# Layer 2's attention: scores on 64-row halves, the next batch's projections between the head steps

### Which function is being tuned?

```python
    def _L2_xattn_ref(query, key, value, Wq, bq, Wk, bk, Wv, bv, Wo, bo, ln_gamma, ln_beta):
...
        residual = query
        q = (query @ Wq + bq).reshape(b, sq, N_HEAD, KEY_DIM)
        k = (key @ Wk + bk).reshape(b, key.shape[1], N_HEAD, KEY_DIM)
        v = (value @ Wv + bv).reshape(b, value.shape[1], N_HEAD, VALUE_DIM)
        scores = jnp.einsum('bqhd,bkhd->bhqk', q, k) / TEMP
        attn = jax.nn.softmax(scores, axis=-1)
        out = jnp.einsum('bhqk,bkhd->bqhd', attn, v).reshape(b, sq, N_HEAD * VALUE_DIM)
        out = out @ Wo + bo + residual
        mu = jnp.mean(out, axis=-1, keepdims=True)
        var = jnp.var(out, axis=-1, keepdims=True)
        return (out - mu) * jax.lax.rsqrt(var + EPS) * ln_gamma + ln_beta
...
    x = x + jnp.tanh(g_xattn[2]) * _L2_xattn_ref(_layernorm(x, axis=-1), ctx_1024, ctx_1024, L2_xattn_Wq, L2_xattn_bq, L2_xattn_Wk, L2_xattn_bk, L2_xattn_Wv, L2_xattn_bv, L2_xattn_Wo, L2_xattn_bo, L2_xattn_ln_gamma, L2_xattn_ln_beta)
```

### What does the change do?

- Keys and queries are held once, not zero-padded, and double-buffered; the values too, in another buffer. The scores of two heads are issued together at each even step, from rows 0 to 63 into bank 0 and from rows 64 to 127 into bank 1.
- The twelve projection pieces ("fills": 4 of keys, 4 of values, 4 of queries) of the next batch are issued between the head steps of the current one, through banks 6 and 5. VectorE empties the values and half of the keys and queries, ScalarE the other half.
- Probabilities times values has bank 4 alone; the spread and the output projection share bank 7. The output projection of the batch before is issued in two halves at steps 5 and 6. The last two heads and the last group of a batch are finished within the first steps of the next one. The steps of the closing layer norm move from steps 0 to 11 to steps 7 to 15.
- The weights of the keys are loaded first, and batch 0's keys are projected ahead of the transposes of the normalized x.

The diff, cut to its core:

```diff
         Wqkv = arena[:, 0:6144].rearrange("p (w c n) -> p w c n", w=3, c=DC)
         Wo2 = arena[:, 6144:8192].rearrange("p (c n) -> p c n", c=8)
-        Q2 = arena[:, 8192:10240].rearrange("p (m t) -> p m t", m=8)
-
-        K2 = arena[:, 10240:14336].rearrange("p (r m t) -> p r m t", r=2, m=8)
-        V2 = arena[:, 14336:16384].rearrange("p (t n) -> p t n", t=TPB)
+        K2 = arena[:, 8192:12288].rearrange("p (r m t) -> p r m t", r=2, m=8)
+        Q2 = arena[:, 12288:16384].rearrange("p (r m t) -> p r m t", r=2, m=8)
+        V2 = ACC[:, :, :].rearrange("p t d -> p (t d)").rearrange("p (r t n) -> p r t n", r=2, t=TPB)
         OT2 = arena[:, 16384:18432].rearrange("p (m t) -> p m t", m=8)
...
         def scores_pe(pe, layer, b, k, r=0):
             s = att[layer]
-            if layer == 2:
-                pe.wait_ge(s.p, b * NH + k + 1 - 2 + PS)
-                bank, q, kk = k % 2, Q2[:, k // 2, :], K2[:, k % 2, k // 2, :]
-            else:
-                pe.wait_ge(s.sm, b * NH + k + 3)
-                h = HEADS[k]
-                bank, q, kk = SBANK[k % 2], QK[0:KR, r, 0, h % 8 * DC + h // 8, :], QK[0:KR, r, 1, h % 8 * DC + h // 8, :]
+            pe.wait_ge(s.sm, b * NH + k + 3)
+            h = HEADS[k]
+            bank, q, kk = SBANK[k % 2], QK[0:KR, r, 0, h % 8 * DC + h // 8, :], QK[0:KR, r, 1, h % 8 * DC + h // 8, :]
             for qt in range(TPB):
...
         def max_dve(dve, layer, b, k):
             s = att[layer]
-            dve.wait_ge(s.s, b * NH + k + 2)
             if layer == 2:
+                dve.wait_ge(s.s, b * (NH // 2) + k // 2 + 1)
                 dve.wait_ge(s.p, b * NH + k + 1)
                 dve.tensor_reduce(nmax[:, k % PS, :], psum[:, k % 2, :].rearrange("p (q k) -> p q k", q=TPB), AX.X,
                                   ALU.max, negate=True).then_inc(s.sm, 1)
                 return
+            dve.wait_ge(s.s, b * NH + k + 2)
...
+        FILLS = 12
+        FILL_AT = {0: 0, 1: 1, 2: 2, 3: 3, 4: 4, 7: 5, 8: 6, 9: 7, 10: 8, 11: 9, 12: 10, 13: 11}
+        FBANK = (6, 5)
+        BY_DVE, BY_ACT = (1, 3, 4, 5, 6, 7, 9, 11), (0, 2, 8, 10)
+
+        def taken2(eng, b, i):
+
+            if i in BY_DVE:
+                eng.wait_ge(taken2_dve, b * 8 + (BY_DVE.index(i) + 1))
+            else:
+                eng.wait_ge(taken2_act, b * 4 + (BY_ACT.index(i) + 1))
+
+        def fill2_pe(pe, b, i):
+            bank = FBANK[i % 2]
+            if i >= 2:
+                taken2(pe, b, i - 2)
+            elif not (isinstance(b, int) and b == 0):
+                taken2(pe, b - 1, FILLS + i - 2)
+            if i == 4:
+                pe.wait_ge(staged2, b + 1)
+            if 4 <= i < 8:
+                t, half = (i - 4) // 2, (i - 4) % 2
+                for c in range(DC):
+                    mm = pe.matmul(psum[:, bank, :], CTb[:, c, t * P:(t + 1) * P],
+                                   Wqkv[:, 2, c, half * 512:(half + 1) * 512], start=(c == 0), stop=(c == DC - 1))
+            else:
+                w, src = (1, CT) if i < 4 else (0, HT)
+                for h in range(2):
+                    m = 2 * (i % 4) + h
+                    for c in range(DC):
+                        mm = pe.matmul(psum[:, bank, h * SEQ:(h + 1) * SEQ], Wqkv[:, w, c, m * P:(m + 1) * P],
+                                       src[:, c, bs(b)], start=(c == 0), stop=(c == DC - 1))
+            mm.then_inc(filled2, 1)
+
+        def take2_act(act, b, r, i):
+
+            act.wait_ge(filled2, b * FILLS + i + 1)
+            for h in range(2):
+                m = 2 * (i % 4) + h
+                src = psum[:, FBANK[i % 2], h * SEQ:(h + 1) * SEQ]
+                if i < 4:
+                    ins = act.activation(K2[:, r, m, :], src, ACT.Identity, bias=bqk[:, 1, m:m + 1])
+                else:
+                    ins = act.activation(Q2[:, r, m, :], src, ACT.Identity, bias=bq8[:, m:m + 1], scale=0.125)
+            ins.then_inc(taken2_act, 1)
+
+        def take2_dve(dve, b, r, i):
+
+            dve.wait_ge(filled2, b * FILLS + i + 1)
+            if not 4 <= i < 8:
+                src = psum[:, FBANK[i % 2], :].rearrange("p (m t) -> p m t", m=2)
+                m = slice(2 * (i % 4), 2 * (i % 4) + 2)
+                if i < 4:
+                    dve.tensor_tensor(K2[:, r, m, :], src, bqk[:, 1, m].unsqueeze(2).broadcast_to([P, 2, SEQ]), ALU.add
+                                      ).then_inc(taken2_dve, 1)
+                else:
+                    dve.scalar_tensor_tensor(out=Q2[:, r, m, :], in0=src, scalar=0.125,
+                                             in1=bq8[:, m].unsqueeze(2).broadcast_to([P, 2, SEQ]), op0=ALU.mult,
+                                             op1=ALU.add).then_inc(taken2_dve, 1)
+                return
+            t, half = (i - 4) // 2, (i - 4) % 2
+            cols = slice(half * 512, (half + 1) * 512)
+            dve.tensor_tensor(V2[:, r, t, cols], psum[:, FBANK[i % 2], :], bv2[:, cols], ALU.add
+                              ).then_inc(taken2_dve, 1)
...
+        def scores2_pe(pe, b, r, k):
+
             s = att[2]
...
+            if k == 0:
+                pe.wait_ge(taken2_act, b * 4 + 4)
+                pe.wait_ge(taken2_dve, b * 8 + 8)
+            pe.wait_ge(s.p, b * NH + k + PS)
+            m = k // 2
+            for qt in range(TPB):
+                for n in range(2):
+                    rows = slice(64 * n, 64 * n + 64)
+                    mm = pe.matmul(psum[:, n, qt * SEQ:(qt + 1) * SEQ], Q2[rows, r, m, qt * P:(qt + 1) * P],
+                                   K2[rows, r, m, :], start=True, stop=True)
+            mm.then_inc(s.s, 1)
+
+        def pv2_pe(pe, b, r, g):
 
             s = att[2]
             copied(pe, 2, b, QUAD * g + QUAD - 1)
-            pe.wait_ge(s.on, b * QUAD + g + 1)
+            if g == 0:
+                pe.wait_ge(taken2_dve, b * 8 + 6)
+            pe.wait_ge(s.on, b * QUAD + g + 2)
             for m in range(2):
                 for kt in range(TPB):
                     for n in range(2):
                         k = QUAD * g + 2 * m + n
-                        mm = pe.matmul(psum[64 * n:64 * n + 64, 4 + g % 2, m * SEQ:(m + 1) * SEQ],
-                                       V2[:, kt, 64 * k:64 * k + 64], PTb[:, k % TS, kt, :], start=(kt == 0),
+                        mm = pe.matmul(psum[64 * n:64 * n + 64, 4, m * SEQ:(m + 1) * SEQ],
+                                       V2[:, r, kt, 64 * k:64 * k + 64], PTb[:, k % TS, kt, :], start=(kt == 0),
                                        stop=(kt == TPB - 1))
...
         def spread2_pe(pe, b, g):
             s = att[2]
-            bk, i = fill_of(b, g)
             pe.wait_ge(s.rx, b * QUAD + g + 1)
-            empty2(pe, b, bk, i)
+            if g:
+                pe.wait_ge(spread2_out, b * QUAD + g)
+            elif not (isinstance(b, int) and b == 0):
+                pe.wait_ge(wo2_out, b * 1)
             for m in range(2):
                 for qt in range(TPB):
-                    mm = pe.transpose(psum[:, 6 + bk, m * SEQ + qt * P:m * SEQ + (qt + 1) * P],
+                    mm = pe.transpose(psum[:, 7, m * SEQ + qt * P:m * SEQ + (qt + 1) * P],
                                       Rsb2[:, qt, m * P:(m + 1) * P], ident[:, :])
-            mm.then_inc(mf[bk], 1)
+            mm.then_inc(spread2, 1)
...
         def onorm2_dve(dve, b, g):
             s = att[2]
-            bk, i = fill_of(b, g)
             dve.wait_ge(s.av, b * QUAD + g + 3)
-            dve.wait_ge(me[bk], base2(b, bk) + i + 2)
-            dve.tensor_tensor(OT2[:, 2 * g:2 * g + 2, :], psum[:, 4 + g % 2, :].rearrange("p (c t) -> p c t", c=DC),
+            dve.wait_ge(spread2_out, b * QUAD + g + 1)
+            if g == 0 and not (isinstance(b, int) and b == 0):
+                dve.wait_ge(wo2_done, b * 1)
+            dve.tensor_tensor(OT2[:, 2 * g:2 * g + 2, :], psum[:, 4, :].rearrange("p (c t) -> p c t", c=DC),
                               Rsb2[:, :, :], ALU.mult).then_inc(s.on, 1)
...
+        def wo2_pe(pe, nb, qt):
 
             s = att[2]
-            pe.wait_ge(s.on, nb * QUAD + 2)
-            empty2(pe, nb, 0, i)
-            for qt in range(TPB):
-                for m in range(8):
-                    mm = pe.matmul(psum[:, 6, qt * D:(qt + 1) * D], OT2[:, m, qt * P:(qt + 1) * P], Wo2[:, m, :],
-                                   start=(m == 0), stop=(m == 7))
-            mm.then_inc(mf[0], 1)
+            if qt == 0:
+                pe.wait_ge(s.on, nb * QUAD + 2)
+                pe.wait_ge(spread2_out, nb * QUAD)
+            for m in range(8):
+                mm = pe.matmul(psum[:, 7, qt * D:(qt + 1) * D], OT2[:, m, qt * P:(qt + 1) * P], Wo2[:, m, :],
+                               start=(m == 0), stop=(m == 7))
+            if qt == TPB - 1:
+                mm.then_inc(wo2_done, 1)
 
 
...
+        Y2_STEPS = {7: y2_dve, 8: y2_stats_dve, 9: y2_aggr_dve, 12: y2_rstd_dve, 13: y2_apply_dve, 14: y2_affine_dve,
```

(198 more changed lines are left out.)

82 lines of the change are left out of this document (25 added, 57 removed).

### What does the profiler show before the change?

How to read it: one execution, slowest core, us unless ns; L and a number is a source line. 1 busy time by engine, 2 the same in 40 slices (tenths; PEclk the granted TensorE clock), 3 DMA queues, 4 the chain that set the end, 5 groups by cost and what they waited for, 6 DMA issues and landing times.

```text
span 2921.8 us, 42516 instructions
## 1 busy us (share of the span) xinstructions
PE 2400.4 (82%) x12748; PEld 1779.5 (61%) x12748; DVE 1241.8 (43%) x3648; ACT 1085.6 (37%) x3133; POOL 477.9 (16%) x683
## 2 busy tenths in 40 slices
PE   3767688799999974999999889999996688719993
PEld 2544355456777753666666656678884255518882
DVE  5868588611111124555555541110014588612222
ACT  3866399411111112444444421212222289502220
POOL 2321133130000013000000022000004133041014
PEclk7988799899999987999999989999998899859996
DMA  7660465122444433000000021025552276024553
GB/s 143 117 142 30 71 111 79 44 83 72 151 155 177 158 106 99 1 1 0 0 0 0 1 98 44 31 76 196 199 196 74 32 126 102 0 105 176 197 200 120
DMA packets 134375, 271.19 MB, mean 93 GB/s; under 512 B 14096, under 2 KB 118588, under 8 KB 125696
## 3 DMA queue, kind: packets, MB, share of 16 engines
q1 hardware_dynamic: 115840, 117.65, 18.7%
q0 software_dynamic: 18432, 152.33, 14.0%
HBM read 214.04 MB, written 56.36 MB: 93 GB/s over the span
## 4 chain that ended last, share of the span: by engine, by line
PE 67%; DVE 11%; issue 7%; ACT 7%; DMA 4%; POOL 3%; SPq 1%; DVEq 0%; ACTq 0%; POOLq 0%
PE psum L1646 18%; PE psum L1657 11%; PE psum L1461 7%; PE psum L1475 5%; PE psum L489 4%; PE psum L968 3%; ACT Pb L518 3%; PE psum L528 3%; PE psum L574 3%; DVE Ssb L505 2%; PE psum L1015 2%; PE psum L1090 2%; DVE PTb L559 2%; DMA arena<-yrows,Pb 2%; PE psum L1039 2%
## 5 line engine op out<-in xcount | busy, mean ns | idle before, releaser
L1646 PE MATMUL psum<-arena 128*128 128x256 f32 (+1 forms) x2400 | 536.9, 382 | 5.8 <-DMA arena<-in_f3r,Pb 3.9
L1646 PEld LDWEIGHTS psum<-arena 128*128 128x128 f32 (+1 forms) x2400 | 438.5, 187 | 95.1 <-issue 22.6
L518 ACT ACTIVATE Pb<-Ssb,nmax 128x256 f32<-128x256 f32 x768 | 380.9, 498 | 137.6 <-DVE nmax L505 131.0
L489 PE MATMUL psum<-arena 96*128 96x256 bf16 (+1 forms) x1280 | 291.2, 328 | 148.9 <-DMA arena<-parts 66.2
L1657 PE MATMUL psum<-arena 128*128 128x256 f32 x1504 | 348.2, 384 | 0.0
L505 DVE CUSTOM_DVE_ANT_0 Ssb<-psum,biasL 128x256 f32<-128x256 f32 x768 | 284.9, 418 | 92.6 <-PE psum L489 61.2
L528 PE MATMUL psum<-ident,Pb 128*128 128x128 f32 x2048 | 314.1, 276 | 1.7 <-ACT Pb L518 1.7
L1657 PEld LDWEIGHTS psum<-arena 128*128 128x128 f32 x1504 | 275.6, 190 | 54.2 <-issue 22.3
L1712 DVE TENSOR_TENSOR arena<-arena,psum 128x256 f32<-128x256 f32 x224 | 94.2, 421 | 501.9 <-ACT arena L1690 501.9
L489 PEld LDWEIGHTS psum<-arena 96*128 96x128 bf16 (+1 forms) x1280 | 145.7, 136 | 254.3 <-DVE nmax L505 111.8
L528 PEld LDWEIGHTS psum<-ident,Pb 128*128 128x128 f32 x2048 | 246.8, 143 | 24.8 <-ACT Pb L518 5.4
(11 more groups left out here) (255 smaller groups left out, 2794.6 us busy)
## 6 DMA issues: line engine op xcount, KB each, us to landing
arena<-parts SPq DMA_DIRECT2D x288, 128.0 KB, 6.0
arena<-xrows SPq DMA_DIRECT2D x64, 256.0 KB, 2.8
yrows<-arena SPq DMA_DIRECT2D x64, 256.0 KB, 2.1
parts<-HT SPq DMA_DIRECT2D x32, 384.0 KB, 3.3
parts<-arena SPq DMA_DIRECT2D x16, 384.0 KB, 3.2
xrows<-arena SPq DMA_DIRECT2D x1, 5888.0 KB, 23.7
arena<-in_f2s SPq DMA_DIRECT2D x2, 2180.0 KB, 10.4
arena<-in_w SPq DMA_DIRECT2D x6, 512.0 KB, 3.9
```

Source lines behind the costliest of these rows:

```text
L489: mm = pe.matmul(psum[:, bank, qt * SEQ:(qt + 1) * SEQ], q[:, qt * P:(qt + 1) * P], kk, start=True, stop=True)
L518: ins = act.activation(Pb[:, k % PS, qt, :], src, ACT.Exp, bias=nmax[:, k % PS, qt:qt + 1], scale=sc, accum_out=acc)
L1646: mm = pe.matmul(psum[0:w, bank + n % 2, 0:GT], wv[:, kc, k * P:k * P + w], XT[:, s, kc, :], start=(kc == 0), stop=(kc == DC - 1))
```

### How long did it take before?

| | us |
|---|---|
| median of 3 runs (2917.34 to 2922.53) | 2919.82 |
| span of the profiled execution | 2921.8 |
| TensorE busy, whole span | 2400.4 (82%) |
| VectorE busy, whole span | 1241.8 (43%) |
| ScalarE busy, whole span | 1085.6 (37%) |
| from 1310 to 1370, in the attention of layer 2: TensorE busy | 53.87 of 60 |
| same stretch: VectorE busy | 29.42 of 60 |
| same stretch: ScalarE busy | 22.58 of 60 |

### What was expected?

TensorE was taken as the bound: 49 us of issue plus some 9 of waits and drains, about 58 us a batch. Savings of 54, 3 and about 9 made 66 us less: 2854 us, range 2820 to 2890.

### Faster or slower?

The edit saved 1.5% of the run time.

The changed kernel takes 2880.27 us in the median of 4 runs (2873.84 to 2884.99), the kernel before, on the same chip, 2921.18 us in the median of 4 (2917.34 to 2928.6). The ratio is 0.9847, 95% interval 0.9824 to 0.9870: 1.5% faster.

A forecast was written before the change was run, and what follows sets the result against it.

The forecast's parts named there:

- TensorE bounds this part: Attention of layer 2: TensorE busy 53.87 of 60 us, VectorE and ScalarE about half; 56 us issued per batch, 11 us waits.
- the row halves would run side by side: Score products on two 64-row halves overlap as column halves do: 6.8 us a batch instead of 13.7.
- a lump for waits and drains: Per batch: waiting at steps 8, 12 and 14 plus drains where the shape changes, some 9 us together.
- gain of 9 us a batch: Six inner batches: each falls from 67.1 to about 58 us, saving 9 each, 54 us in all.
- a pair waits for both exponentials: Pair's scores wait for the last pair's exponentials, over 4 us with hand-overs; VectorE meets other work between the two maxima.
- 2 to 3 us each on steps 8, 12 and 14: Waiting expected at each of these steps, where TensorE has only 3 to 5 us of other work.
- an ideal 49: TensorE's issue per batch in us with the halves side by side, down from 56, before waits and drains.
- the first and last batch and the early keys: Savings outside the six inner batches: 3 us for batch 0's early keys, about 9 for last and first batch together.
- if the halves don't run side by side, about 2890: Fallback total in us: up to 7 us a batch come back, partly inside waits.
- the prediction's worst case: Halves not overlapping and VectorE's order making pairs take 8.7 us: batch 70 us, kernel 2942 us; slower given 0.04.

### Why was the prediction right in direction and too high in size?

The main cause of the gain is that the next batch's projections are issued between the head steps. With them there, but one head a step and each score product over 128 rows as before, a batch took 60.5 us, against 67.1 to 68.8 in the kernel before and 60.8 in the changed one. (The keys were not zero-padded in that run, as there is no room for two padded copies. So it has the work of a padded kernel, not its numbers, and is not one to use; the batches' distances are what is compared.) It works through TensorE's idle time: waits of 6.4 us a batch before, 1.6 in that run. In four of the seven later batches before, the values' sixteen records also took 8.76 to 8.83 us instead of 7.13, behind a wait of 2.2 us. One batch of each kind in the kernel before:

```profile
1349.27 7.13 PE L1015 MATMUL psum<-arena 128*128 128x512 f32 x16 [2.19 <-ACT arena L1072]
1416.35 8.83 PE L1015 MATMUL psum<-arena 128*128 128x512 f32 x16 [2.19 <-ACT arena L1072]
```

The mean granted clock of a stretch of 60 us with a slow one was 0.97, its lower level of 1.2 GHz for a part of it, and with the projections interleaved on 128 rows it stayed at 1.00. Over the six distances counted, three of them with a slow one, that is 0.8 us a batch. Some 1.8 us a batch of that gain stand in no row. An estimate from the rows covers them: idle is counted from a record's modelled end, 0.16 us behind where the next could have started (four transposes last 0.60 us and take 0.44 to the next start), and a head's scores behind a wait take 0.97 us instead of 0.87. Six waits a batch before scores and three others, against one with the projections interleaved, make about 1.9 us. The double buffers of queries, keys and values come with this part and were not tried apart.

The pairs of heads on 64-row halves bring nothing on top of it, as the change has them: what they save on TensorE is lost again in waits, 5.9 us a batch against 1.6. One after another, with interleaved projections throughout:

| one step at a time | a batch, us | difference |
|---|---|---|
| one head a step, 128 rows | 60.5 | |
| one head a step, 64 rows | 65.5 | +5.0: a lone half costs 1.05 us against 0.87, and its 128-row neighbours start later |
| two heads announced together, halves kept apart by transposes | 70.6 | +5.1: TensorE waits 6.4 us against 1.5, as a pair waits for both exponentials; the scores' own time stays at 16.9 us |
| the halves side by side (the change) | 60.8 | -9.8: eight records in 1.14 us, so the scores' own time falls from 16.9 to 8.5 us |
| both row maxima taken first | 57.6 | -3.2: in the inner batches the waits before scores fall from 3.4 to 0.3 us a batch |

The Trainium skill, TensorEngine Tiling (Array Packing), Key Properties, says that changing the tiling mode drains TensorE and that tiles run matmuls in parallel. The traces agree on both: the transposes behind 64-row scores take 0.50 us to the next start and behind 128-row scores 0.44, and two halves together take 1.06 us, as one alone, their records starting two at a time.

Point by point:

- That TensorE bounds this part was right: with the projections interleaved and one head a step on 128 rows it was busy 58.45 of every 60 us.
- That the row halves would run side by side was right. Its size was not: the prediction took 6.9 us a batch off TensorE by doubling the rate of the records. Two heads with their transposes took 2.62 us on 128 rows (twice 0.87 and 0.44) and 2.00 as a pair (1.06, 0.50 and 0.44), so 5.0 us a batch. The price of changing between 64-row and 128-row products was put only into a lump for waits and drains. The sum took most of the gain of 9 us a batch from the halves and 2 from fewer waits and drains; measured, the interleaved projections alone brought 7.4 on 128 rows and the pairs nothing more. That the total still fell into the range of 2820 to 2890 is in part luck.
- That a pair waits for both exponentials, and that VectorE's program order makes it worse, was right: moving the second maximum ahead of fill, multiplication and norm steps took about 31 us off the changed kernel. The prediction put 2 to 3 us each on steps 8, 12 and 14. The scores waited 3.5 us a batch in all, about 1.6 at step 10, 0.6 to 0.9 at step 14 and 1.0 to 1.1 at step 0 of the next batch, and nothing at steps 8 and 12. The prediction named no wait for two others: the spread of the reciprocal sums, which now shares a bank with the output projection, waits 1.5 us a batch for VectorE to empty it, and the output projection waits 1.0 for the last multiplication.
- The term that failed is the sum of waits and drains, "some 9 us" a batch over an ideal 49. It was 11.8: a batch took 60.8 us, not 58. Of its 9 the prediction gave 6 to 9 to the waits on three steps, and so at most 3 to the changes of shape. Measured, 5.9 are waits and 5.9 are none. Into the second part go the records around each change of shape, which start later, and what a wait costs beyond its idle, as above. The ideal was also a little low: the products of probabilities and values took 7.5 us a batch, not 6.8. The prediction read 0.105 us a record out of sixteen in 1.95 us, which is 0.12, and 0.21 us for one of 256 columns out of 32 in 7.14 us, which is 0.22. Over six inner batches the gain is 43 us where 54 were forecast.
- For the first and last batch and the early keys the prediction took 12 us; the rest of the attention's gain is 5.5 (48.1 less 42.6). The keys of batch 0 did run early, but VectorE and ScalarE have to empty them ahead of their own norm work, and the transposes that follow began 7.75 us after GpSimd's first instruction behind the x update instead of 5.53. In the last batch there are no projections left to fill the waits: its scores waited 2.6, 3.3 and 4.1 us, and behind the longest the eight records took 2.08 us:

```profile
1616.59 2.08 PE L1003 MATMUL psum<-arena 64*128 64x256 f32 x8 [4.07 <-ACT Pb L520]
```

- The fallback "if the halves don't run side by side, about 2890" was wrong. With the halves kept apart a batch at full clock took 70.6 us, 9.8 more than with them together, where up to 7 were allowed; that is the 70 us of the prediction's worst case. Later batches took 74 and 77 us with the mean granted clock at 0.91 to 0.94, and the kernel 2986 us, above the worst case's 2942. With the pairs put alone into the kernel before it took 3051 us, at a mean granted clock of 0.85. Neither sum had a term for the clock.

The forecast was 66 us less, 2854 us; the kernel took 2880.3 us, 40.9 less.

### What carries over to other kernels?

Before halving the work of an operation, price what surrounds it: a narrower shape costs at every change of shape, and a group of two waits for both. Here work from the next iteration placed between dependent steps, with 128-row scores left as they were, was worth as much a batch as both ideas together, 7.4 us against 7.1. Where one engine issues two of something at once, the engine that answers should answer both before anything else: that change of order alone was worth about 31 us here.

### What did the runs show of the hardware?

A float32 product over 64 rows with nothing of the other half beside it is not cheaper than one over 128: 1.05 us against 0.87 for a head, neighbours of another shape included. The dearer part lies at the change of shape: inside the group the records start 0.216 us apart on 64 rows and on 128. The order in which the products of the two halves are written made no difference: eight records in 1.14 us either way, starting two at a time. The Trainium skill, TensorE: Matmul & The Clock Gate, The mechanism, says that matmuls start and end strictly in program order; by that rule the swapped order should have cost an estimated 0.6 us a pair (seven starts 0.216 us apart instead of four), and it cost nothing. The trace does not name the halves of the records, so this is left open. Waits of 2 to 4 us of TensorE, repeated, pulled its mean granted clock from 0.99 to 0.85, and the scores of a pair behind such a wait took 2.08 us instead of 1.14.
